# A fused attention and FP4 feed-forward kernel: centring moved to ScalarE, a pipeline two steps deeper, steps that open with the transposes of x and the values product

## The chip, the cores and the metric

One core of a Trainium2 chip runs the whole kernel. The metric is the device time of one execution in microseconds (us). The kernel before takes 2248.44 us, the median of 3 runs (2247.0 to 2250.52). A core has five engines with queues of their own: TensorE (PE), VectorE (DVE), ScalarE (ACT), GpSimd (POOL) and SyncE (SP, which starts the DMA transfers). They meet by semaphores only.

## What is computed

8 sequences of 2048 tokens with 256 features, in float32. A causal attention with one head of 256, a residual and a layer norm, and then a gated feed-forward block whose activations and weights are rounded to FP4 in blocks of 16, again with a residual and a layer norm.

```python
q = (y @ Wq + bq) / 16; k = y @ Wk + bk; v = y @ Wv + bv
w = softmax(where(causal, q @ k.T, -inf))
x = layernorm(y + (w @ v) @ Wo + bo)              # no gain, eps 1e-5

def quant(x):                                     # blocks of 16 along the last dim
    scale = max(max|block| / 6, 1e-12)
    return GRID[searchsorted(MID, |x / scale|)] * sign(x) * scale   # 0 .5 1 1.5 2 3 4 6

gate, up = quant(x) @ quant(w_gate).T, quant(x) @ quant(w_up).T     # 704 columns each
h = silu(gate) * up
out = layernorm(x + quant(h) @ quant(w_down).T)
```

## The kernel before

**Tiles and steps.** A tile is 128 tokens; there are 16 in a sequence and 128 in all. The kernel is one software pipeline: step t, in a loop on every engine, does attention for tile t and later stages for earlier tiles, and the number of steps is 128 + LAG, with LAG = 5. Each engine executes its part of a step in the order in which the code writes it; nothing is reordered. i is the place of tile t in its sequence, and `groups(i)` = i // 4 + 1 is the number of groups of 512 keys that its scores need, so steps grow with i.

**Products.** Every float32 operand of a product is split into a high and a low part of type fp32r, and `three` (L933) issues three matmuls, hi x hi, lo x hi and hi x lo. ScalarE copies the high part out of PSUM (`pT_hi`, `xT_hi`, `v_hi`, `hT_hi`, ...), VectorE subtracts it and writes the low part (`pT_lo`, ...). Wq and Wk are merged into one matrix ahead of the loop, Wv and Wo too, so keys are the transposed y itself (`yT`), held for the whole sequence, and values are y @ wvo.

**A step on TensorE (L1034).** Transposes of the probabilities of tile t-1, groups 0 and 1 (`turn_p`); scores of tile t; a part of the work on the next chunk of 4 tiles (`chunk_work`: two pairs of transposes of y, two pieces of q); products of probabilities and values (`with_v`) in between; values of tile t; the transposes of the quantized x of tile t-2 (L1160); the last group of `with_v`; transposes of h of tile t-4; gate and up product of tile t-2 in two halves; down product of tile t-4. Where the next chunk begins a new sequence, all four parts of its work are done in the step i = 15, since `yT` has room for just one sequence. Scores, values, x and the gate and up halves share the four banks of psS, so the gate and up product waits for exp of tile t.

**VectorE (L711)** takes the maxima of the scores, the exp bias, all low parts, both layer norms (statistics, and centring and scaling at L909 and L914), the residual (L820), the product of silu and up (L737), block maxima, block scales (L747, L750, L754), and for the rounding to FP4 the power of two of each element: a mask of the exponent (L759) and a multiplication and maximum that make the magic number (L765). The order is written out by hand, with a second one for short steps (`short`).

**GpSimd (L434)** divides by the block scale (L421), adds and subtracts the magic number (L441, L443 for x; L462, L467 for h), multiplies by the scale (L447, L427), computes 1/sqrt of the variances as a power (L458, L477), and multiplies y by a vector (L413), whose sum ScalarE takes (L515). That sum is a shift of the scores of each row, which goes into the exp bias.

**ScalarE (L527)** does the copies of high parts, exp over all keys of a tile, and silu. Exp and silu lie in different tables, so it loads a table twice in a step.

**SyncE** loads y one chunk ahead into one of two halves of `y_in`, once the residuals of the chunk that was there are computed (`yb_set`), and stores each finished tile `x2`.

Of the kernel before, what the change touches and what calls it, by code (L numbers as in the profile page):

```python
# [25 lines left out]
F32 = mybir.dt.float32  # L26
# [18 lines left out]
LAG = 5  # L45
# [4 lines left out]
MAGIC = 1.5 * 2.0 ** 22  # L50
EXPONENT = 0x7F800000
# [13 lines left out]
PREP_ATTN = PREP_FIRST_M + 8  # L65
# [8 lines left out]
def program(nc, y, Wq, bq, Wk, bk, Wv, bv, Wo, bo, wg, wu, wd, out):  # L74
    ctx = ExitStack()
    with ctx:
# [8 lines left out]
        wvo_hi, wvo_lo = sb("wvo_hi", [P, KH, H], F32R), sb("wvo_lo", [P, KH, H], F32R)  # L85
# [3 lines left out]
        shift_w = sb("shift_w", [P, H])  # L89
# [4 lines left out]
        minus_half = sb("minus_half", [P, 1])  # L94
# [3 lines left out]
        yT_hi, yT_lo = sb("yT_hi", [P, KH, SEQ], F32R), sb("yT_lo", [P, KH, SEQ], F32R)  # L98
        y_shift = sb("y_shift", [P, H])
        qT_hi, qT_lo = sb("qT_hi", [P, 2, KH, ROWS], F32R), sb("qT_lo", [P, 2, KH, ROWS], F32R)  # L100
        v_hi, v_lo = sb("v_hi", [P, TILES, H], F32R), sb("v_lo", [P, TILES, H], F32R)
        pT_hi, pT_lo = sb("pT_hi", [P, 2, ROWS], F32R), sb("pT_lo", [P, 2, ROWS], F32R)
        probs = sb("probs", [P, 2, SEQ])
        yb = sb("yb", [P, 2, H])
        z1, x1 = sb("z1", [P, H]), sb("x1", [P, 4, H])
        xv, xp = sb("xv", [P, H]), sb("xp", [P, H])
        xq = sb("xq", [P, H])
        xT_hi, xT_lo = sb("xT_hi", [P, H], F32R), sb("xT_lo", [P, H], F32R)
        ffn = sb("ffn", [P, 4, INNER])
        gate, h, hv, hp = (ffn[:, n, :] for n in range(4))  # L110
        hq = sb("hq", [P, 2, 2, HPAD])
        hT_hi, hT_lo = sb("hT_hi", [P, 2, HPAD], F32R), sb("hT_lo", [P, 2, HPAD], F32R)
        z2, x2 = sb("z2", [P, H]), sb("x2", [P, 2, H])
# [7 lines left out]
        st1, mv1, ve1, rstd1 = sb("st1", [P, 6]), sb("mv1", [P, 2]), sb("ve1", [P, 1]), sb("rstd1", [P, 1])  # L121
        st2, mv2, ve2, rstd2 = sb("st2", [P, 6]), sb("mv2", [P, 2]), sb("ve2", [P, 1]), sb("rstd2", [P, 1])
        xamax, xdiv, xinv = (sb(n, [P, H // BLOCK]) for n in ("xamax", "xdiv", "xinv"))
        hamax, hdiv, hinv = (sb(n, [P, INNER // BLOCK]) for n in ("hamax", "hdiv", "hinv"))
# [50 lines left out]
        x1_done = sem("x1_done")  # L175
        x_scale = sem("x_scale")
        x_exponent = sem("x_exponent")
        x_magic = sem("x_magic")
        h_scale = sem("h_scale")
        h_exponent = sem("h_exponent")  # L180
        h_magic = sem("h_magic")
        ln2 = sem("ln2")
        x2_done = sem("x2_done")
        yb_set = sem("yb_set")
        y_shift_set = sem("y_shift_set")
        row_shift_set = sem("row_shift_set")
        rstd1_set = sem("rstd1_set")
        rstd2_set = sem("rstd2_set")
# [20 lines left out]
        raw_d = sb("raw_d", [P, DW])  # L209

        w_magic = sb("w_magic", [P, 2, DW])
# [67 lines left out]

        def exists(tile, end):  # L280

            return tile >= 0 and (end is None or tile < end)

        def chunk_work(t, end=None):

            c, r = t // CHUNK + 1, t % CHUNK
            if not exists(c * CHUNK, end):
                return []  # L290
            work = [("pair", 2 * c), ("pair", 2 * c + 1), ("piece", (c, 0)), ("piece", (c, 1))]
            if c % CHUNKS:
                return [work[r]]
            return work if r == CHUNK - 1 else []

        def short(t):

            return 1 <= t % TILES <= CHUNK
# [8 lines left out]
        def pair_cols(pair):  # L307

            n = pair % (TILES // 2)
            return slice(n * 2 * P, (n + 1) * 2 * P)  # L310
# [20 lines left out]
        def _(sp):  # L331
# [22 lines left out]
            sp.dma_start(raw_d[:, :].rearrange("p (k n) -> p k n", n=INNER),  # L354
# [22 lines left out]
        def _(pool):  # L377
# [5 lines left out]
            pool.memset(hq[:, :, :, :], 0.0).then_inc(consts_set, 1)  # L383
            pool.memset(raw_ones, 1.0).then_inc(consts_set, 1)

            for slot in range(2):
                pool.memset(x2[:, slot, :], 0.0).then_inc(stored[slot], 16)
            pool.memset(wd_hi[:, :, :].bitcast(F32), 0.0).then_inc(consts_set, 1)
            pool.memset(wd_lo[:, :, :].bitcast(F32), 0.0).then_inc(consts_set, 1)
            pool.wait_ge(consts_set, 8)  # L390
# [7 lines left out]
            up, up_magic = raw_gu[:, DW:FW], w_magic[:, 1, :]  # L398
# [9 lines left out]
            def shift_product(it, t):  # L408

                wait(pool, y_loaded[(t // CHUNK) % 2], y_landed(it, t))  # L410

# [817 lines left out]
```

## Time and profile before

| | |
|---|---|
| median of 3 runs | 2248.44 us (2247.0 to 2250.52) |
| profiled execution | 2246.83 us |
| its span, first to last instruction | 2245.0 us |
| mean granted clock of TensorE | 0.977 of full speed |
| busy: TensorE, VectorE | 2085.6 us, 1862.9 us |
| busy: GpSimd, ScalarE | 1415.0 us, 1103.8 us |

The profile is one execution as the hardware profiler recorded it. "Busy" is time in which an engine executes an instruction; matmuls are pipelined and their ends are modelled, so neighbours overlap. The mean of a group of instructions includes what an instruction waits for after it has started. "L914" is line 914 of the kernel before. "128x256 f32<-128x256 f32" is the shape that is written and the shape that is read, partitions by elements. A row of busy times by stretch gives the stretch in us from the start of the span, its length, then the busy us and the number of instructions (x) of PE, of PE's weight loads, of DVE, ACT and POOL, and at the end the granted clock of TensorE (1.00 is 2.4 GHz, 0.50 is 1.2 GHz), the busy share of the DMA engines and GB/s. A row of a timeline gives start, length and the instruction.

### The profile page before, as it was taken

The page shows a single profiled execution, that of the slowest core. Times are in us where ns is not written, and L with a number is a line of the kernel's source. Part 1 is how long each engine was busy: PE and PEld are TensorE (multiplying, and loading weights), DVE is VectorE, ACT ScalarE, POOL GpSimd, SP SyncE. Part 2 cuts the span into 40 slices and gives each one's busy share as a digit, 9 for nine tenths or more (in the row PEclk, how much of TensorE's full clock was granted, in tenths as well). Part 3 has the DMA queues.
Part 4 walks back from the last instruction along what each step waited for, and adds up shares of the span by engine and source line. Part 5 has one row for each costly group of instructions (what it writes and reads, how often), then busy time and mean ns, then how long its engine had stood idle before and what let it go on. Part 6 is the DMA issues. An engine that isn't in the chain of part 4 may idle for free.

```text
span 2245.0 us, 40465 instructions
## 1 busy us (share of the span) xinstructions
PE 2085.6 (93%) x14292; PEld 1958.7 (87%) x14292; DVE 1862.9 (83%) x5043; ACT 1103.8 (49%) x2114; POOL 1415.0 (63%) x1429
## 2 busy tenths in 40 slices
PE   3799998999989999899988999899998999989997
PEld 3689997999888998799988999789998899978997
DVE  7887789887898778987799877988779887898776
ACT  1445454544555545555554554455454554554542
POOL 4476557765577656765567655676556765577556
PEclk7899999999999999999999999999999999999998
DMA  2000000000000000000000000000000000000000
GB/s 76 10 18 18 8 20 17 20 18 8 18 20 18 20 15 11 17 20 18 18 20 8 18 19 15 19 20 9 17 18 19 18 20 8 18 17 20 8 8 15
DMA packets 39178, 39.37 MB, mean 18 GB/s; under 512 B 3521, under 2 KB 38722, under 8 KB 38978
## 3 DMA queue, kind: packets, MB, share of 16 engines
q1 hardware_dynamic: 38978, 36.78, 5.3%
q8 instruction: 116, 1.90, 0.4%
q14 instruction: 84, 0.69, 0.1%
HBM read 19.99 MB, written 16.78 MB: 16 GB/s over the span
## 4 chain that ended last, share of the span: by engine, by line
PE 55%; DVE 26%; POOL 11%; issue 4%; ACT 3%; DMA 0%; SPq 0%; POOLq 0%; DVEq 0%; ACTq 0%
PE psS L935 9%; PE psS L937 9%; PE psS L936 9%; PE psO L935 7%; PE psO L937 6%; PE psO L936 6%; DVE xp L759 3%; POOL hq L427 3%; DVE hamax L741 2%; DVE ffn L737 2%; DVE x L914 2%; PE psA L1070 2%; POOL ffn L462 2%; DVE chunk_max L800 2%; POOL ffn L421 2%
## 5 line engine op out<-in xcount | busy, mean ns | idle before, releaser
L564 ACT ACTIVATE probs<-psS,exp_bias 128x128 f32<-128x128 f32 (+15 forms) x128 | 149.7, 1170 | 579.8 <-DVE exp_bias L812 579.8
L935 PE MATMUL psS<-wgu_hi,xT_hi 128*128 128x352 f32 x1024 | 346.4, 338 | 25.5 <-DVE xT_lo L833 24.5
L935 PE MATMUL psO<-v_hi,pT_hi 128*128 128x256 f32 x1088 | 332.1, 305 | 16.8 <-DVE pT_lo L723 16.7
L936 PE MATMUL psS<-wgu_lo,xT_hi 128*128 128x352 f32 x1024 | 333.2, 325 | 0.0
L937 PE MATMUL psS<-wgu_hi,xT_lo 128*128 128x352 f32 x1024 | 332.9, 325 | 0.0
L937 PE MATMUL psO<-v_hi,pT_lo 128*128 128x256 f32 x1088 | 311.3, 286 | 0.0
L936 PE MATMUL psO<-v_lo,pT_hi 128*128 128x256 f32 x1088 | 310.5, 285 | 0.0
L458 POOL TENSOR_TENSOR rstd<-ve,minus_half 128x1 f32<-128x1 f32 x128 | 94.6, 739 | 268.9 <-DVE ve L848 268.9
L421 POOL TENSOR_TENSOR xv<-x,xinv 128x256 f32<-128x256 f32 x128 | 79.7, 622 | 278.5 <-DVE xinv L754 278.5
L935 PE MATMUL psS<-yT_hi,qT_hi 128*128 128x512 f32 (+3 forms) x640 | 242.8, 379 | 1.6 <-DVE wd_lo L709 1.5
L935 PEld LDWEIGHTS psO<-v_hi,pT_hi 128*128 128x128 f32 x1088 | 210.1, 193 | 28.0 <-DVE pT_lo L723 24.8
L937 PE MATMUL psS<-yT_hi,qT_lo 128*128 128x512 f32 (+3 forms) x640 | 233.5, 365 | 0.0
L936 PE MATMUL psS<-yT_lo,qT_hi 128*128 128x512 f32 (+3 forms) x640 | 231.9, 362 | 0.0
L935 PEld LDWEIGHTS psS<-wgu_hi,xT_hi 128*128 128x128 f32 x1024 | 196.4, 192 | 36.9 <-DVE xT_lo L833 36.6
L462 POOL TENSOR_TENSOR ffn<-ffn 128x704 f32<-128x704 f32 x128 | 219.2, 1712 | 14.2 <-DVE ffn L765 14.2
L935 PE MATMUL psO<-wd_hi,hT_hi 128*128 128x256 f32 x768 | 217.6, 283 | 6.5 <-DVE hT_lo L729 6.4
L467 POOL TENSOR_TENSOR ffn<-ffn 128x704 f32<-128x704 f32 x128 | 218.3, 1706 | 7.1
L800 DVE TENSOR_REDUCE chunk_max<-psS 128x1 f32<-128x512 f32 (+2 forms) x320 | 184.3, 599 | 41.8 <-PE psS L937 22.6
L937 PE MATMUL psO<-wd_hi,hT_lo 128*128 128x256 f32 x768 | 216.6, 282 | 0.0
L936 PE MATMUL psO<-wd_lo,hT_hi 128*128 128x256 f32 x768 | 216.6, 282 | 0.0
L936 PEld LDWEIGHTS psO<-v_lo,pT_hi 128*128 128x128 f32 x1088 | 210.8, 194 | 1.3
L937 PEld LDWEIGHTS psO<-v_hi,pT_lo 128*128 128x128 f32 x1088 | 210.5, 194 | 0.0
(155 smaller groups left out, 6416.3 us busy)
## 6 DMA issues: line engine op xcount, KB each, us to landing
y_in<-in_L_attn_y_all SPq DMA_DIRECT2D x32, 512.0 KB, 3.9
out<-x SPq DMA_DIRECT2D x128, 128.0 KB, 1.7
raw_d<-in_L_ffn_w_down SPq DMA_DIRECT2D x1, 704.0 KB, 7.4
ffn<-in_L_ffn_w_gate SPq DMA_DIRECT2D x1, 640.0 KB, 5.1
ffn<-in_L_ffn_w_up SPq DMA_DIRECT2D x1, 640.0 KB, 6.2
probs<-in_L_attn_Wq SPq DMA_DIRECT2D x1, 256.0 KB
probs<-in_L_attn_Wk SPq DMA_DIRECT2D x1, 256.0 KB
probs<-in_L_attn_Wv SPq DMA_DIRECT2D x1, 256.0 KB
```

Of the source, the lines that this page charges most:

```text
L421: pool.tensor_tensor(blocks(out), blocks(src), spread(inv, n), ALU.mult).then_inc(done, 1)
L427: pool.tensor_tensor(hq[:, tile % 2, :, 0:HALF].rearrange("p a (b k) -> p a b k", k=BLOCK), hp.rearrange("p (a b k) -> p a b k", a=2, k=BL ...
L458: pool.tensor_tensor(rstd2[:, :], ve2[:, :], minus_half[:, :], ALU.pow).then_inc(rstd2_set, 1)
L462: pool.tensor_tensor(hv, hv, hp, ALU.add).then_inc(h_quant, 1)
L467: pool.tensor_tensor(hp, hv, hp, ALU.subtract).then_inc(h_quant, 1)
L564: act.activation(probs[:, t % 2, 0:(i + 1) * P], psS[:, 0:(i + 1) * P], ACT.Exp, bias=exp_bias[:, t % 2:t % 2 + 1], accum_out=row_sum[:, t ...
L737: dve.tensor_tensor(h[:, a * HALF:(a + 1) * HALF], gate[:, a * HALF:(a + 1) * HALF], up_bank(a)[:, 0:HALF], ALU.mult).then_inc(h_done, 1)
L759: dve.tensor_scalar(magic.bitcast(U32), v.bitcast(U32), EXPONENT, None, ALU.bitwise_and).then_inc(done, 1)
L800: dve.tensor_reduce(chunk_max[:, c:c + 1], psS[:, lo:hi], AX.X, ALU.max).then_inc(max_part, 1)
L935: pe.matmul(dst, a_hi, b_hi, start=first, stop=False)
L936: pe.matmul(dst, a_hi, b_lo, start=False, stop=False)
L937: return pe.matmul(dst, a_lo, b_hi, start=False, stop=last)
```

## The change

- **Centring on ScalarE.** VectorE no longer centres and scales x1. ScalarE writes `nx1` = mean - z1 (the negative of the centred value, not yet scaled); the factor 1/sqrt(variance) goes into the block scale of x (`xscale`, one more VectorE operation in place of one of the two former scalings) and into z2, which becomes one scalar_tensor_tensor. For x2, ScalarE centres (`c2`) in one step and scales in the next.
- **Magic numbers.** The exponent mask on VectorE is replaced by Abs with a factor 2^22 on ScalarE, and the multiplication and maximum by a maximum alone, whose output is of type fp32r.
- **One power.** Both variances are brought together in one two-column operation on VectorE (`ve`) and one power on GpSimd (`rstd`), a ring of 8, which is GpSimd's last instruction of a step.
- **Residual** (`yb`) on GpSimd.
- **Shift from two columns.** `wvo` gets 258 columns, the 257th being the shift's vector, the last one zeros. The shift of each row is then a column of the values product. GpSimd's multiplication and ScalarE's sum go.
- **Later stages.** LAG 7. x is divided on GpSimd in step t for tile t-2 (was the end of the step for t-1), its transposes and the gate and up product are those of tile t-3, h is quantized for t-4, transposed and multiplied for t-5, z2 is for t-6, x2 for t-7.
- **Order.** TensorE opens the step with the transposes of x and the values product, ScalarE and VectorE with their high and low parts. There is one order for all steps. VectorE ends with both halves of silu times up, the block maxima and scales of h and x.
- **Rings.** `yT` has 5 chunks, and `v` 17 tiles, so the work on the next chunk is one part a step throughout. Buffers of the preparation are laid over others.

```diff
-LAG = 5
+LAG = 7
+RING = CHUNKS + 1
+V_SLOTS = TILES + 1
+V_COLS = H + 2
+SPREAD = 2.0 ** 22
```

A step on GpSimd:

```diff
+                if has(4):
+                    quant_div(h_quant, it, t - 4, hv, h, hinv[:, :], INNER // BLOCK, h_scale, 4, 4)
+                if has(2):
+                    quant_div(x_quant, it, t - 2, xv[:, :], nx1[:, (t - 2) % 6, :], xinv[:, :], H // BLOCK,
+                              x_scale, 4, 3)
+                if has(0):
+                    residual(it, t)
+                if has(4):
+                    wait(pool, h_magic, after_tile(it, t - 4, more=1))
+                    pool.tensor_tensor(hv, hv, hp.bitcast(F32), ALU.add).then_inc(h_quant, 1)
+                    wait(pool, h_quant, after_tile(it, t - 4, 4, 2))
+                    pool.tensor_tensor(hp.bitcast(F32), hv, hp.bitcast(F32), ALU.subtract).then_inc(h_quant, 1)
+                    h_times_scale(it, t - 4)
...
+                if has(1) or has(6):
+
+                    wait(pool, var_set, t)
+                    pool.tensor_tensor(rstd[:, t % 8, :], ve[:, :], minus_half[:, :], ALU.pow).then_inc(rstd_set, 1)
```

A step on ScalarE:

```diff
+                def size_of(quant, tile, dst, src, done):
+
+                    wait(act, quant, after_tile(it, tile, 4, 1))
+                    act.activation(dst, src, ACT.Abs, scale=SPREAD).then_inc(done, 1)
+
+                if has(3):
+                    wait(act, turned_x, after_tile(it, t - 3, more=1))
+                    act.activation(xT_hi[:, :], x_bank[:, 0:H], ACT.Copy).then_inc(xT_hi_set, 1)
+                if has(0):
+                    wait(act, v_done, after_tile(it, t, more=1))
+                    act.activation(row_shift[:, t % 2:t % 2 + 1], value_bank[:, H:H + 1], ACT.Identity,
+                                   bias=shift_b[:, :]).then_inc(row_shift_set, 1)
...
                 copy_p(0)
                 copy_p(1)
+                if has(4):
+                    size_of(h_quant, t - 4, hp.bitcast(F32), hv, h_abs)
...
                 if has(2):
+                    size_of(x_quant, t - 2, xp[:, :].bitcast(F32), xv[:, :], x_abs)
...
+                if has(6):
+
+                    wait(act, ln2, after_tile(it, t - 6, 3, 3))
+                    act.activation(c2[:, t % 2, :], nz2[:, :], ACT.Identity, scale=-1.0, bias=mv2[:, 0:1]).then_inc(c2_set, 1)
+                if has(7):
+
+                    wait(act, rstd_set, t - 1)
+                    wait(act, c2_set, after_tile(it, t - 7, more=1))
+                    wait(act, stored[(t - 7) % 2], 16 * ((t - 7) // 2 + 1))
+                    act.activation(x2[:, (t - 7) % 2, :], c2[:, (t - 7) % 2, :], ACT.Identity,
+                                   scale=rstd2(t - 7)).then_inc(x2_done, 1)
...
+                if has(1):
+
+                    wait(act, ln1, after_tile(it, t - 1, 4, 4))
+                    act.activation(nx1[:, (t - 1) % 6, :], z1[:, :], ACT.Identity, scale=-1.0,
+                                   bias=mv1[:, 0:1]).then_inc(nx1_set, 1)
```

A step on VectorE:

```diff
-                def exponents(done, quant, tile, v, magic):
-
-                    wait(dve, quant, after_tile(it, tile, 4, 1))
-                    dve.tensor_scalar(magic.bitcast(U32), v.bitcast(U32), EXPONENT, None,
-                                      ALU.bitwise_and).then_inc(done, 1)
...
-                    dve.tensor_scalar(magic, magic, MAGIC, MAGIC, ALU.mult, ALU.max).then_inc(done, 1)
+                def magics(done, size, tile, magic):
+
+                    wait(dve, size, after_tile(it, tile, more=1))
+                    dve.tensor_scalar(magic, magic.bitcast(F32), 1.5 * SPREAD, None, ALU.max).then_inc(done, 1)
...
                         dve.tensor_reduce(chunk_max[:, c:c + 1], psS[:, lo:hi], AX.X, ALU.max).then_inc(max_part, 1)
+                        if c == 0 and groups(i) > 1:
+                            h_magics()
...
+                if has(2):
+                    magics(x_magic, x_abs, t - 2, xp[:, :])
...
+                    wait(dve, rstd_set, t)
+                    wait(dve, x_quant, after_tile(it, t - 3, 4, 4))
+                    dve.tensor_scalar(xscale[:, (t - 1) % 2, :], xsize[:, :], rstd1(t - 1), -1.0 / NUDGE,
+                                      ALU.mult, ALU.mult).then_inc(x_scale, 1)
```

A step on TensorE:

```diff
+                if has(3):
+
+                    wait(pe, x_quant, after_tile(it, t - 3, 4, 4))
+                    wait(pe, h_done, after_tile(it, t - 4, 2, 2))
+                    for k in range(KH):
+                        mm = pe.transpose(x_bank[:, k * P:(k + 1) * P], xq[:, (t - 3) % 2, k * P:(k + 1) * P], ident[:, :])
+                    mm.then_inc(turned_x, 1)
+                if has(0):
+
+                    if has(4):
+                        wait(pe, silu_done, after_tile(it, t - 4, 2, 2))
...
+                    mm.then_inc(v_done, 1)
                 turn_p(0, last_a)
                 turn_p(1, last_b)
                 if has(0):
                     scores()
+                for kind, which in chunk_work(t, end):
+                    if t > 0:
+                        before = chunk_work(t - 1)[0]
+                        wait(pe, work_split(before[0]), work_counted(it, *before))
+                    do_work(it, kind, which)
                 if n > 1:
                     with_v(0)
                 turn_p(2, (pT_lo_set, after_group(it, tp, 1)))
                 if n > 2:
                     with_v(1)
                 turn_p(3, (pT_lo_set, after_group(it, tp, 2)))
                 if n > 3:
                     with_v(2)
-                if not last_first:
-                    with_v(n - 1)
+                with_v(n - 1)
```

## Rows read from the trace of the kernel before

**Rows 1.** The page, busy time of each engine over the whole span.
```profile
PE 2085.6 (93%) x14292; PEld 1958.7 (87%) x14292; DVE 1862.9 (83%) x5043; ACT 1103.8 (49%) x2114; POOL 1415.0 (63%) x1429
```

**Rows 2.** Busy time by stretch: i = 1, 2, 3-4, 5-6, 8, 0, last steps.
```profile
867.40:878.00 10.60, 9.69 (x73) 9.24 (x73) 10.39 (x26) 6.93 (x15) 6.68 (x8) 1.00 0.04 14
878.00:894.00 16.00, 13.06 (x80) 12.12 (x79) 14.63 (x38) 7.13 (x15) 10.98 (x11) 0.89 0.03 10
894.00:925.50 31.50, 26.37 (x172) 24.40 (x171) 30.76 (x77) 14.91 (x30) 21.95 (x22) 0.95 0.09 26
925.50:957.20 31.70, 28.02 (x195) 25.92 (x194) 28.24 (x74) 15.78 (x32) 24.84 (x24) 1.00 0.03 9
...
972.30:988.70 16.40, 15.78 (x113) 14.84 (x112) 14.56 (x45) 8.48 (x16) 10.95 (x12) 1.00 0.03 9
...
1121.60:1137.90 16.30, 16.30 (x134) 16.22 (x133) 13.38 (x40) 8.90 (x18) 11.22 (x12) 1.00 0.04 10
...
2199.20:2245.00 45.80, 32.67 (x217) 31.00 (x215) 27.70 (x77) 8.34 (x18) 27.47 (x26) 0.87 0.05 15
```

**Rows 3.** Timeline of TensorE: start, length, then the matmul (256, 128 and 352 columns).
```profile
819.77 0.28 PE L937 MATMUL psO<-v_hi,pT_lo 128*128 128x256 f32 x1
819.89 0.49 PE L1095 MATMUL psA<-ident,hq 128*128 128x128 f32 x3
820.21 0.49 PE L1095 MATMUL psB<-ident,hq 128*128 128x128 f32 x3
...
820.86 0.32 PE L937 MATMUL psS<-wgu_hi,xT_lo 128*128 128x352 f32 x1
821.02 0.32 PE L935 MATMUL psS<-wgu_hi,xT_hi 128*128 128x352 f32 x1
```

**Rows 4.** TensorE's waits: who, for whom, total us, times, longest.
```profile
PE psS L1160 <- POOL xq L447: 62.5, 24, 4.9
```

**Rows 5.** VectorE by line: busy us, mean ns, then idle before and its releaser.
```profile
L914 DVE TENSOR_SCALAR x<-z,mv,rstd 128x256 f32<-128x256 f32 x128 | 105.5, 824 | 83.5 <-POOL rstd L477 83.5
L759 DVE TENSOR_SCALAR ffn<-ffn 128x704 uint32<-128x704 uint32 x128 | 87.7, 685 | 4.8 <-POOL ffn L421 4.7
L759 DVE TENSOR_SCALAR xp<-xv 128x256 uint32<-128x256 uint32 x128 | 86.1, 673 | 0.7 <-POOL xv L421 0.7
L820 DVE TENSOR_TENSOR yb<-y_in,vbias 128x256 f32<-128x256 f32 x128 | 85.6, 669 | 0.0
```

**Rows 6.** GpSimd by line, the same columns.
```profile
L462 POOL TENSOR_TENSOR ffn<-ffn 128x704 f32<-128x704 f32 x128 | 219.2, 1712 | 14.2 <-DVE ffn L765 14.2
...
L427 POOL TENSOR_TENSOR hq<-ffn,hscale 128x704 f32<-128x704 f32 x128 | 180.3, 1408 | 12.9
...
L458 POOL TENSOR_TENSOR rstd<-ve,minus_half 128x1 f32<-128x1 f32 x128 | 94.6, 739 | 268.9 <-DVE ve L848 268.9
L441 POOL TENSOR_TENSOR xv<-xv,xp 128x256 f32<-128x256 f32 x128 | 94.1, 735 | 96.7 <-DVE xp L765 96.7
...
L421 POOL TENSOR_TENSOR xv<-x,xinv 128x256 f32<-128x256 f32 x128 | 79.7, 622 | 278.5 <-DVE xinv L754 278.5
```

**Rows 7.** Timeline of VectorE in i = 2, from the maximum to the exp bias.
```profile
882.96 0.49 DVE L800 TENSOR_REDUCE chunk_max<-psS 128x1 f32<-128x384 f32 x1
...
883.89 0.26 DVE L812 TENSOR_SCALAR exp_bias<-neg_max,row_shift 128x1 f32<-128x1 f32 x1
```

**Rows 8.** Timeline of GpSimd and VectorE in i = 3.
```profile
895.30 1.70 POOL L467 TENSOR_TENSOR ffn<-ffn 128x704 f32<-128x704 f32 x1
...
895.48 1.67 DVE L759 TENSOR_SCALAR xp<-xv 128x256 uint32<-128x256 uint32 x1
```

**Rows 9.** ScalarE by line, the columns of rows 5.
```profile
L552 ACT ACT_TABLE_LOAD x126 | 161.7, 1283 | 2.3
...
L564 ACT ACTIVATE probs<-psS,exp_bias 128x128 f32<-128x128 f32 (+15 forms) x128 | 149.7, 1170 | 579.8 <-DVE exp_bias L812 579.8
...
L515 ACT ACTIVATE y_shift<-y_shift,shift_b 128x256 f32<-128x256 f32 x128 | 65.8, 514 | 42.8 <-POOL y_shift L413 42.8
```

More of the change, by code:

```diff
@@ L290, in chunk_work @@
                 return []
[L291 to L298, printed above, removed]
+            return [[("pair", 2 * c), ("pair", 2 * c + 1), ("piece", (c, 0)), ("piece", (c, 1))][r]]
         def work_counted(it, kind, which):
@@ L444, in step @@
+                    wait(pool, turned_x, after_tile(it, t - 4, more=1))
+                    wait(pool, x_scale, after_tile(it, t - 2, 4, 4))
                     wait(pool, x_quant, after_tile(it, t - 2, 4, 3))
-                    wait(pool, turned_x, after_tile(it, t - 3, more=1))
-                    pool.tensor_tensor(blocks(xq[:, :]), blocks(xp[:, :]), spread(xscale[:, t % 2, :], H // BLOCK),
-                                       ALU.mult).then_inc(x_quant, 1)
-                if has(4) and short(t - 1):
-                    h_times_scale(it, t - 4)
@@ L697, in _ @@
             assert count[0] == PREP_GU
[L698 removed]
+            w_scales(down, 0, SIXTH / NUDGE)
             rest_of_work(0, *first_work[2])
@@ L874, in step @@
-                for item in work[0:1] if len(work) == 1 else work[2:3]:
+                if not (has(0) and groups(i) > 1):
+                    h_magics()
+                if has(6):
+                    wait(dve, ln2, after_tile(it, t - 6, 3, 2))
+                    dve.bn_aggr(mv2, st2[:, :]).then_inc(ln2, 1)
+                rest_of_p(2)
+                rest_of_p(3)
+                if has(2):
+                    magics(x_magic, x_abs, t - 2, xp[:, :])
+                for item in work:
@@ L875, in step @@
                     rest_of_work(it, *item)
-                if late and has(3):
-                    exponents(h_exponent, h_quant, t - 3, hv, hp)
                 if has(1):
@@ L883, in step @@
                     wait(dve, pv_group, after_group(it, t, 0))
-                    wait(dve, ln1, after_tile(it, t - 1, 5, 1))
+                    wait(dve, yb_set, after_tile(it, t - 1, more=1))
+                    wait(dve, nx1_set, after_tile(it, t - 2, more=1))
+                    wait(dve, ln1, after_tile(it, t - 1, 4, 1))
                     dve.scalar_tensor_tensor(out=z1[:, :], in0=psO[:, 0:H], scalar=row_inv[:, :],
                                              in1=yb[:, (t - 1) % 2, :], op0=ALU.mult, op1=ALU.add).then_inc(ln1, 1)
-                if late and has(3):
-                    magics(h_magic, h_exponent, t - 3, hp)
@@ L1173, in step @@
                     turn_h(1)
-                next_chunk(3)
-                if has(2):
-                    wait(pe, xT_lo_set, after_tile(it, t - 2, more=1))
+                if has(3):
+                    wait(pe, xT_lo_set, after_tile(it, t - 3, more=1))
                     if has(0):
```

439 lines of the change are left out of this document (164 added, 275 removed).

## The prediction

> **What bounds the kernel now.** I read four views in this order. First the page: in a span of 2245.0 us TensorE is busy for 93%, VectorE for 83%, GpSimd 63%, ScalarE 49% [rows 1]. On average TensorE is the bound, but an average over steps of different sizes hides the answer. So second, busy times step by step, cut at the end of each down product [rows 2]. I name a step by the place i, in its sequence, of the tile whose scores it computes. Step i = 0 shows TensorE busy for all of its 16.30 us, and i = 10 to 15 look the same (seven such steps): nothing but less TensorE work could shorten them. The steps i = 2 to 6 are different. i = 2 takes 16.00 us with TensorE busy for 13.06 and VectorE for 14.63; i = 3 and 4 together take 31.50 with TensorE 26.37 and VectorE 30.76.
>
> Third, what a step's TensorE work takes when nothing holds it up. "Busy" runs to each matmul's modelled end and hides gaps of up to some 0.2 us, so I go by the starts: 0.16 apart for 352 columns, 0.12 for 256, 0.32 for three transposes, so 0.11 each [rows 3]; on that line 512 columns take 0.23 (an estimate). Every step has 24 gate and up matmuls (3.84), 18 of the down product (2.16), 6 of the values (0.72), 2 transposes of x and 6 of h (0.88): 7.6 us. To this come the scores (6 matmuls for each full group of 512 keys, 1.38, and a last group of 0.7 to 1.4), 0.47 for each key tile of the tile before (a transpose and three matmuls), and work on the next chunk (0.44 for a pair of transposes, 1.4 for a piece of q). This gives floors of 9.3, 11.1, 11.9, 12.0, 12.5, 14.3, 15.1, 15.2 for i = 1 to 8, and 16.3 for i = 0, which is what i = 0 measures, so I trust the count. Against rows 2 a sequence loses 1.3 (i = 1), 4.9 (2), 7.6 (3 and 4), 4.9 (5 and 6) and 1.2 (8), in all 19.9 us. Over 8 sequences that is 159 us, the most that removing stalls can give.
>
> Fourth, who makes TensorE wait: its transposes of x wait 62.5 us for GpSimd's xq, the longest of its waits [rows 4]. GpSimd in turn waits 278.5 us for VectorE's xinv [rows 6]. So it is VectorE's in-order queue that sets the short steps.
>
> **VectorE.** Each step it loses the centring of x1 (0.824), the exponent masks of h and x (0.685, 0.673) and the residual (0.669) [rows 5], 2.85 us, and the scaling of x2, an addition of epsilon and a 44-wide scaling, for which I put 0.8 (an estimate: x2 is 256 wide as x1's, at half its mean since it seldom meets GpSimd, and the two small ones at 0.2). From 1862.9/128 = 14.6 us a step it goes to 10.9 [rows 1]. Neighbouring instructions overlap in the timeline (the exp bias starts 0.93 after the maximum, with 0.49 + 0.26 and two between [rows 7]), so its real need is rather 9 to 10. That is below every floor but that of i = 1.
>
> Much of what is lost was waiting for GpSimd: a mask of 256 columns took 1.67 us where a GpSimd instruction of 1.70 had begun 0.18 earlier [rows 8]. The magic of x stays, now while GpSimd adds and subtracts h: I charge 0.3 to 1.7 a step on VectorE (one such instruction) and take 1.5. The magic of h comes when GpSimd has at most a residual to do: 0 to 0.8, taken as 0.1.
>
> The Trainium skill (SBUF — State Buffer, Who interferes with whom) states that a VectorE instruction in a two-port mode and a GpSimd instruction exclude each other for the whole instruction. By that rule the trace agrees, with the 1.67 just shown, and it speaks against the place of x's magic; whether the new output type of the magics changes the mode, no row here shows.
>
> **ScalarE.** It loses the shift sum (0.514 and its accumulator). It gains a copy of one column, four 256-wide activations from SBUF (0.514 each, as the shift sum) and Abs over 704 columns: between 0.514 (256 columns) and 1.17 (the mean exp, 1088 columns), on the line between them 0.87 [rows 9]. Net 0.87 + 3 x 0.514, about +2.4: in i = 2, 7.13 becomes 9.5 [rows 2], below 11.1. Its order matters more. In i = 2, counted from the end of the gate and up products, exp starts at 5.6; Abs of x, a piece of q, c2, x2, two copies of h, a table load of 1.28 [rows 9], two silus, x1 and a second table load follow, some 7.5 us at about 0.45 an activation, so it is free at 13.1, and the copy of the next xT_hi is wanted at 13.4. The fit is close, and silu comes 0.6 late for VectorE's tail. I charge 0.3 us in i = 2 to 4, 0.2 in 5, 6 and 8.
>
> **GpSimd.** The shift product is replaced by the residual, the same kind and size; of two powers one goes (at most 0.74). 1415.0/128 = 11.1 a step becomes about 10.4 [rows 1, 6]. It is below 11.1, but tied in a new ring: maximum of the scores and magic of h on VectorE, then on GpSimd three operations on h (1.71 + 1.71 + 1.41) and three on x (0.735 + 0.735 + 0.62) with 0.08 between dependent ones, 7.2 us to xq [rows 6]. TensorE opens its next step with xq. For i = 2: down 2.16, x 0.22, values 0.72, transposes 0.22, scores 1.07, so the scores end at 4.4; to the exp bias 1.2 [rows 7], magic 0.5, so GpSimd starts at 6.1 and xq is there at 13.3. TensorE wants it at 11.1 + 2.15 = 13.2: cost 0.1. i = 3: the same sum gives 13.95 against 14.0, nothing. From i = 4 on the magic follows the first of several maxima, so it comes earlier; nothing. i = 1: 12.8 against 11.4, cost 1.4 to 1.6. VectorE waits at its end for GpSimd's power (14.0 in i = 2), needs 1.4 for its head (xT_lo, v_lo, z2, pT_lo) and is ready at 15.6, where the next scores end at 15.5: 0.1 again.
>
> **TensorE.** Two more value columns are 768 x 2 columns at 0.12/256, under 1 us in all. The transposes of x and the values used to stand ahead of the last group of pT and v; now nothing does. In i = 12 and 13 that group needs exp, its copy and its remainder, some 4.1 us after the scores, and TensorE has 3.8 of work: 0.3 to 0.4 each, 0.7 a sequence. The works on the next chunk move from i = 15 to 12 to 15, the same sum. On the sync queue the loads wait for the residual as before; it now runs ahead of h's arithmetic on GpSimd, with most of a step to land in: nothing.
>
> **Sum.** i = 1 to 6 and 8 take 10.60 + 16.00 + 31.50 + 31.70 + 16.40 = 106.2 [rows 2]. After: 10.9 + (11.1 + 0.5) + (11.9 + 0.3) + (12.0 + 0.3) + (12.5 + 0.2) + (14.3 + 0.2) + (15.2 + 0.2) = 89.6, so 16.6 less. Back come 0.7 (i = 12, 13) and 0.9, half of one drop of the granted clock: i = 2 shows 0.89 over 16 us, so 3.5 us at 1.2 instead of 2.4 GHz, costing 1.7; a wait of 1.5 us ahead of i = 2 may or may not bring it back. That leaves 15.0 a sequence. The first one fills and differs, so 7.6 of them: 114 us. Against it, the pipeline is two steps deeper: the steps after the last tile take 45.8 us now (the last row of [rows 2]), two more cost between nothing (the work is the same) and 17 (twice the 8.5 that a late one takes); I take 10, and 1 for the preparation. 2245 - 114 + 11 = 2142 us of span. The median of the runs is 2248.4, 3.4 above the profiled span: **2146 us**.
>
> **The rivals.**
> (1) Forecast, all queues nearly fit under TensorE: 2120 to 2170. Chance 0.57.
> (2) The ring turns slower. If in i = 1 to 6 h's magic also waits for GpSimd (0.8), ScalarE's chain comes out 1 us longer and the clock drops stay, these steps cost 1.5 to 2 us more each: 10 a sequence, 80 us, 2170 to 2235, middle 2220. For it: three chains end within 0.5 us of TensorE in i = 2 and 3. Against it: from i = 4 on there is some 1 us of slack. 0.24.
> (3) All stalls go and the deeper pipeline costs nothing: 2248 - 159 = 2090; down to there from 2120. 0.10.
> (4) Slower: VectorE ends every step with a wait for GpSimd's last instruction, and GpSimd's work waits for a magic in the middle of VectorE's next. No step is shorter than that ring R. The seven steps of 106.2 us lose from R = 106.2/7 = 15.2 on; I work out 11.2 to 11.6. It would need two or three instructions of 1.7 held up one behind the other. At R = 16.5: 7 x 1.3 x 8 = 73 more, and the tail: 2330. 0.06.
> (5) VectorE isn't what the short steps wait for, and the time stays: 0.03. Against it: busy 30.76 of 31.50 us in i = 3 and 4.
>
> The Trainium skill (Perfetto Trace Analysis, Optimizing Scalar/DVE Operations) warns that moving work between VectorE and GpSimd might not help, because they share a port. Here that is the residual alone; no row separates it, and in the sum nothing hangs on it.
>
> Range: 2105 to 2215, the upper part for (2). About 0.2% (4.5 us) is what a measurement can tell. Faster 0.91, same 0.03, slower 0.06.
>
> **What would show it.** Steps i = 2 to 5 at 11.5 to 13 us with TensorE busy throughout; VectorE's busy time near 1400 us (10.9 x 128), ScalarE's near 1410, GpSimd's near 1330; TensorE's waits for xq left around i = 1 only, some 1.5 us each; x's magic with a mean over 1 us. Wrong would be: i = 2 to 6 all of one length above the floors (the ring), waits for exp or pT_lo of more than 1 us in i = 12 and 13, or a tail above 65 us.

## The result and the profile after

The changed kernel takes 2175.86 us (median of 4 runs, 2174.91 to 2175.99), the kernel before beside it 2248.35: a ratio of 0.9676, 95% interval 0.9659 to 0.9693. It is faster by 72.5 us. The forecast was 2146, with a range of 2105 to 2215.

Busy time of each engine, the page of the changed kernel (before: [rows 1]):

```profile
span 2173.1 us, 40518 instructions
...
PE 2060.7 (95%) x14296; PEld 1935.8 (89%) x14296; DVE 1670.4 (77%) x4153; ACT 1341.8 (62%) x2623; POOL 1331.1 (61%) x1309
```

Busy times by stretch of the changed kernel, the steps of [rows 2] in their order (i = 1, 2, 3 and 4, 5 and 6, 8, 0, and all that follows the last tile's scores), then a whole sequence:

```profile
1091.00:1102.50 11.50, 10.00 (x73) 9.22 (x72) 10.85 (x28) 8.77 (x19) 8.90 (x8) 1.00 0.04 14
1102.50:1115.20 12.70, 11.86 (x79) 10.72 (x78) 11.88 (x31) 9.07 (x19) 10.29 (x11) 1.00 0.03 10
1115.20:1142.10 26.90, 25.10 (x173) 22.92 (x172) 24.57 (x61) 18.64 (x38) 21.53 (x22) 1.00 0.10 31
1142.10:1170.00 27.90, 27.31 (x193) 25.81 (x193) 24.29 (x63) 19.54 (x40) 20.34 (x20) 1.00 0.03 10
1185.10:1200.40 15.30, 15.30 (x114) 14.79 (x113) 12.38 (x33) 10.34 (x20) 10.18 (x10) 1.00 0.03 10
1333.50:1350.60 17.10, 16.65 (x133) 16.23 (x132) 12.21 (x33) 10.79 (x22) 10.22 (x10) 1.00 0.03 9
2112.20:2173.10 60.90, 41.28 (x265) 39.01 (x263) 32.45 (x78) 19.60 (x43) 33.97 (x30) 0.87 0.05 16
1073.90:1333.50 259.60, 253.65 (x1778) 238.86 (x1777) 202.99 (x513) 168.01 (x328) 163.58 (x160) 1.00 0.05 17
```

The gain is where it was looked for: the seven steps i = 1 to 6 and 8 went from 106.2 to 94.3 us. It is smaller than the 16.6 of the sum. VectorE is also still busy for 24.57 of 26.90 us in i = 3 and 4, where the prediction gave it 10.9 a step, 21.8 for the two.

TensorE's waits in the changed kernel (waiting line, for whom, total us, times, longest):

```profile
PE psO L875 <- DVE pT_lo L721: 21.4, 35, 2.0
PE psO L875 <- DVE hT_lo L727: 19.0, 39, 5.3
PE psS L1063 <- POOL late L473: 14.2, 24, 3.5
PE psS L875 <- ACT probs L555: 12.5, 30, 1.0
```

The wait for xq (here `late`, L473) fell from the 62.5 us of [rows 4] to 14.2, and that for xT_lo from 24.5 to 1.5. Those for pT_lo (16.7 before), hT_lo (6.4) and exp (2.0) have grown, so four waits of like size are left.

What VectorE does with its time, by line, as in [rows 5]:

```profile
L864 DVE TENSOR_SCALAR xscale<-xsize,rstd 128x16 f32<-128x16 f32 x128 | 160.1, 1251 | 0.0
...
L746 DVE TENSOR_SCALAR xp<-xp 128x256 fp32r<-128x256 f32 x128 | 93.1, 728 | 68.7 <-ACT xp L536 68.5
...
L857 DVE TENSOR_SCALAR xsize<-xamax 128x16 f32<-128x16 f32 x128 | 14.0, 110 | 0.1
```

The costliest instruction of VectorE in a step writes 16 numbers per partition: xscale takes 1.25 us. xsize, of the same kind and width but with constants alone, takes 0.11. The timeline of the changed kernel at the seam between i = 3 and i = 4, GpSimd's row first, then VectorE's, shows why:

```profile
1129.37 1.39 POOL L434 TENSOR_TENSOR ffn<-ffn,hinv 128x704 f32<-128x704 f32 x1
```
```profile
1129.35 0.25 DVE L861 RECIPROCAL xinv<-xsize 128x16 f32<-128x16 f32 x1
1129.52 1.27 DVE L864 TENSOR_SCALAR xscale<-xsize,rstd 128x16 f32<-128x16 f32 x1
1130.71 0.41 DVE L755 TENSOR_TENSOR xT_lo<-psS,xT_hi 128x256 fp32r<-128x256 f32 x1
...
1134.11 0.26 DVE L793 TENSOR_SCALAR exp_bias<-neg_max,row_shift 128x1 f32<-128x1 f32 x1
...
1135.62 1.54 DVE L746 TENSOR_SCALAR xp<-xp 128x256 fp32r<-128x256 f32 x1 [1.17 <-ACT xp L536]
```

VectorE releases hinv, GpSimd starts at once to divide h by it, for 1.39 us, and the next tensor_scalar of VectorE is shut out until that is done. Nearly every step ends in this way (128 xscales have a mean of 1.25 us), and xT_lo, v_lo, z2, pT_lo, the maxima and the exp bias of the next step queue behind it.

### The profile page after: what moved, and what is told of

Same layout as the page of the kernel before. It is cut to its first block, busy times and chain, and to the rows that moved or that the text cites. A ratio compares the mean times of both kernels' runs of the same rounds, so it can differ in the third digit from the quotient of the medians.

```text
span 2173.1 us, 40518 instructions
## 1 busy us (share of the span) xinstructions
PE 2060.7 (95%) x14296; PEld 1935.8 (89%) x14296; DVE 1670.4 (77%) x4153; ACT 1341.8 (62%) x2623; POOL 1331.1 (61%) x1309
## 4 chain that ended last, share of the span: by engine, by line
PE 72%; DVE 17%; issue 5%; POOL 3%; ACT 2%; DMA 0%; SPq 0%; DVEq 0%; POOLq 0%; ACTq 0%
PE psS L875 12%; PE psS L877 12%; PE psS L876 12%; PE psO L875 8%; PE psO L877 7%; PE psO L876 7%; PE psA L1017 2%; PE psB L1017 2%; DVE xscale L864 2%; DVE pT_lo L721 2%; DVE chunk_max L779 2%; PE psA L1043 1%; PE psB L1043 1%; PE psC L875 1%; DVE ffn L735 1%
## 5 line engine op out<-in xcount | busy, mean ns | idle before, releaser
L434 POOL TENSOR_TENSOR ffn<-ffn,hinv 128x704 f32<-128x704 f32 x128 | 178.1, 1391 | 329.8 <-DVE hinv L853 327.3
L875 PE MATMUL psS<-wgu_hi,xT_hi 128*128 128x352 f32 x1024 | 340.2, 332 | 14.0 <-ACT probs L555 12.5
L875 PE MATMUL psO<-v_hi,pT_hi 128*128 128x256 f32 x1088 | 324.5, 298 | 21.4 <-DVE pT_lo L721 21.4
L735 DVE TENSOR_TENSOR ffn<-ffn,psS 128x352 f32<-128x352 f32 x256 | 129.3, 517 | 142.4 <-PE psS L877 80.0
L721 DVE TENSOR_TENSOR pT_lo<-psA,pT_hi 128x512 fp32r<-128x512 f32 (+1 forms) x192 | 118.3, 616 | 133.2 <-ACT pT_hi L519 133.2
L779 DVE TENSOR_REDUCE chunk_max<-psS 128x1 f32<-128x512 f32 (+2 forms) x320 | 190.8, 600 | 28.1 <-PE psS L1007 14.4
```

The source lines that it names most:

```text
L434: pool.tensor_tensor(blocks(out), blocks(src), spread(inv, n), ALU.mult).then_inc(done, 1)
L721: dve.tensor_tensor(pT_lo[:, slot, 0:w], psAB(g)[:, 0:w], pT_hi[:, slot, 0:w].bitcast(F32), ALU.subtract).then_inc(pT_lo_set, 1)
L735: dve.tensor_tensor(h[:, a * HALF:(a + 1) * HALF], gate[:, a * HALF:(a + 1) * HALF], up_bank(a)[:, 0:HALF], ALU.mult).then_inc(h_done, 1)
L779: dve.tensor_reduce(chunk_max[:, c:c + 1], psS[:, lo:hi], AX.X, ALU.max).then_inc(max_part, 1)
L875: pe.matmul(dst, a_hi, b_hi, start=first, stop=False)
```

## The experiments

Theory A: the steps still stalled (i = 0 to 5) wait for VectorE, and on VectorE for xscale, which GpSimd shuts out. Rivals: the ring is GpSimd's 7.2 us of arithmetic (B); ScalarE's chain (E); or GpSimd's load (D). Times are medians, with the ratio to the kernel before and its 95% interval. The changed kernel stands at 2175.9 (0.9676).

**Experiment 1, xscale moved.** The instruction leaves the end of the step and stands in the next, ahead of the magic of h.

```diff
                 def h_magics():
+                    if has(2):
+                        wait(dve, rstd_set, t - 1)
+                        wait(dve, x_quant, after_tile(it, t - 4, 4, 4))
+                        dve.tensor_scalar(xscale[:, t % 2, :], xsize[:, :], rstd1(t - 2), -1.0 / NUDGE,
+                                          ALU.mult, ALU.mult).then_inc(x_scale, 1)
                     if has(4):
                         magics(h_magic, h_abs, t - 4, hp)
...
-                    dve.tensor_scalar(xscale[:, (t - 1) % 2, :], xsize[:, :], rstd1(t - 1), -1.0 / NUDGE,
-                                      ALU.mult, ALU.mult).then_inc(x_scale, 1)
```

> The changed kernel (2175.9 us) with one instruction moved: the 16-wide scaling xscale on VectorE stands in the next step, just ahead of the magic of h, when GpSimd waits for that magic, and no more at the end of the step, where GpSimd starts to divide h. Theory A (xscale is shut out for GpSimd's whole instruction, 1.27 us against 0.14, and so VectorE's head and with it exp bias and exp come 1.1 us late in i = 0 to 5): xscale's mean falls to 0.1 to 0.3, the steps i = 1 to 5 shorten by 0.5 to 1.1 us each, i = 0 by 0.6, 2136 to 2152 us. Rival B (the ring is GpSimd's 7.2 us of arithmetic and ScalarE's chain, and xscale's wait lies beside them): xscale's mean falls all the same, steps i = 1 to 5 keep 11.5, 12.7, 12.8, 14.0, 13.6, and the time stays within 5 us of 2176.

2154.8 us (0.9587; 0.9571 to 0.9603). The row of xscale:

```profile
L774 DVE TENSOR_SCALAR xscale<-xsize,rstd 128x16 f32<-128x16 f32 x128 | 29.6, 231 | 0.0
```

Moving 16 numbers per partition to another place gave 21 us. The steps i = 0 to 5 take 16.8, 11.3, 12.2, 12.4, 13.5, 13.2 instead of 17.1, 11.5, 12.7, 12.8, 14.0, 13.6 us. Theory A holds against B, but only half: of 1.0 us on VectorE (1.25 less 0.23), 0.2 to 0.5 reached each step. The time lies 3 us above the range of A: something else came next.

**Experiment 2, the magic of x moved too.** To experiment 1 comes: Abs of x ahead of exp on ScalarE, the magic of x between xscale and the magic of h on VectorE. (The lines that go at the old places are not shown.)

```diff
                     size_of(h_quant, t - 4, hp.bitcast(F32), hv, h_abs)
+                if has(2):
+                    size_of(x_quant, t - 2, xp[:, :].bitcast(F32), xv[:, :], x_abs)
...
+                    if has(2):
+                        magics(x_magic, x_abs, t - 2, xp[:, :])
                     if has(4):
                         magics(h_magic, h_abs, t - 4, hp)
```

> As the kernel with xscale moved, and the magic of x too: ScalarE takes Abs of x ahead of exp, and VectorE makes the magic of x between xscale and the magic of h, so all three two-port instructions of VectorE lie where GpSimd is idle. Theory A: x's magic falls from a mean of about 0.8 us to 0.3, the remainder of h ahead of the down product comes earlier, the down product's waits (19 us) mostly go: 5 to 15 us below the kernel with xscale alone moved, some 2125 to 2145. Rival C (the down product waits for ScalarE's copies of h behind c2 and x2, or exp now comes later by the 0.4 of Abs): no gain over it, or up to 5 us lost.

2154.1 us (0.9582; 0.9568 to 0.9596): no gain over experiment 1, outside A's range and inside C's. The magic of x fell from 0.82 to 0.287 us as expected, and the down product's waits for hT_lo from 18.2 to 8.9. But TensorE's waits, to be compared with the changed kernel's above, now are:

```profile
PE psS L1064 <- POOL late L473: 26.1, 24, 2.7
PE psO L876 <- DVE pT_lo L721: 14.1, 27, 1.7
PE psO L876 <- DVE hT_lo L727: 8.9, 3, 5.0
```

So there is no gain, as rival C has it, though not for C's reason: the wait for xq, 14.4 us in experiment 1, is 26.1 here. The magic of x now stands ahead of the magic of h, with which GpSimd's work to xq begins. That is the chain of the prediction's GpSimd part. The run doesn't separate what the magic of x costs at its old place from what it costs at the new one; experiments 5 and 6 come back to it.

**Experiments 3, 4 and 7, one part undone at a time.** The residual back on VectorE behind the exp bias; the centring of x1 back on VectorE; the exponent masks back on VectorE, with the multiplication ahead of the maximum, and Abs off ScalarE.

```diff
+                    dve.tensor_tensor(yb[:, t % 2, :], y_in[:, t % (2 * CHUNK), :], vbias[:, :], ALU.add).then_inc(yb_set, 1)
```
```diff
+                    dve.tensor_scalar(nx1[:, (t - 1) % 6, :], z1[:, :], mv1[:, 0:1], -1.0,
+                                      ALU.subtract, ALU.mult).then_inc(nx1_set, 1)
```
```diff
+                        exponents(h_abs, h_quant, t - 4, hv, hp)
                         magics(h_magic, h_abs, t - 4, hp)
...
+                    exponents(x_abs, x_quant, t - 2, xv[:, :], xp[:, :])
                     magics(x_magic, x_abs, t - 2, xp[:, :])
```

> The changed kernel with one part undone: the residual is on VectorE again, behind the exp bias, and GpSimd has 0.73 us less a step. Theory A (VectorE's queue is still what short steps wait for, and the residual meets GpSimd's addition to h there): the residual takes 0.42 to 1.7 us, steps i = 1 to 5 and some 0 lengthen by 0.4 to 1.5 us, 2185 to 2220 us. Rival D (GpSimd's load is what holds the ring): 2165 to 2176.

> The changed kernel with the centring of x1 (not the scaling) back on VectorE, ahead of the addition of epsilon, and off ScalarE. Theory A: it takes 0.4 to 1.8 us, since GpSimd works on h and x then, and comes ahead of silu times up; steps i = 1 to 5 lengthen by 0.4 to 1.5 us each: 2185 to 2225 us. Rival E (ScalarE's chain of silu, centring and table load is the near bound in short steps, so 0.5 us off it helps): 2160 to 2176.

> The changed kernel (2175.9 us) with one part undone: the exponents of h and x are masked on VectorE again (a mask and then a multiplication and maximum) and Abs leaves ScalarE, which has 1.2 us less. Theory A (VectorE's queue sets the short steps, and what is put there meets GpSimd): 0.8 us a step where GpSimd is idle, up to 2.7 where it is not, i = 1 to 6 longer by 0.8 to 2 us: 2200 to 2245 us. Rival E (ScalarE's chain is the near bound): at most 2180.

Measured: residual 2182.6 us (0.9711; 0.9696 to 0.9725), 6.7 slower; centring 2184.4 (0.9719; 0.9705 to 0.9734), 8.5 slower; masks 2200.3 (0.9781; 0.9767 to 0.9796), 24.5 slower. The first and second fall a little short of the ranges expected, the third lies at its lower end; all three go the way of A, and D and E, as what alone sets the steps, are out: less work on GpSimd or ScalarE, put on VectorE, costs. The residual is the dearest single instruction on VectorE (0.860 us) and costs the step least; VectorE's idle time ahead of the magic of x, where it waits for ScalarE's Abs, takes up part of it (68.5 us in the changed kernel, 24.3 here). Together the three are worth some 40 of the 72.5 us, if they add up. The deeper stages, the single power, the shift's column and the rings were not undone one by one, so the other 32 us are not divided among them.

**Experiment b1, one part done alone in the kernel before.** Abs on ScalarE in place of both masks, the magic as one maximum; order and stages of before.

```diff
-                if has(2):
-                    exponents(x_exponent, x_quant, t - 2, xv[:, :], xp[:, :])
...
+                if has(2):
+                    size_of(x_quant, t - 2, xp[:, :].bitcast(F32), xv[:, :], x_exponent)
                 copy_p(0)
                 copy_p(1)
...
+                if has(3) and not late:
+                    size_of(h_quant, t - 3, hp.bitcast(F32), hv, h_exponent)
                 copy_p(2)
```

> The kernel before (2248.4 us) with one part of the change alone: Abs on ScalarE in place of the two exponent masks on VectorE, and the magic as one maximum. Theory A (the short steps were bound by VectorE's queue, so what leaves it comes off them one for one): the masks cost 0.685 + 0.673 us a step as a mean and 1.67 + 1.04 in i = 2 and 3; i = 2 to 6 shorten by 1.3 to 2.5 us each, 2170 to 2205 us. Rival H (the change works by its order and deeper stages, and the masks hid behind waits): 2230 to 2250.

2289.9 us (1.0188; 1.0171 to 1.0205): slower by 43, against both theories. The same exchange that gains 24.5 us in the new order loses 43 in the old one. Two things show in its trace; no run separates them. First, on VectorE (row one and three) and GpSimd (row two) in its i = 4:

```profile
1204.93 1.44 DVE L760 TENSOR_SCALAR hscale<-hamax 128x44 f32<-128x44 f32 x1
```
```profile
1204.62 1.71 POOL L469 TENSOR_TENSOR ffn<-ffn 128x704 f32<-128x704 f32 x1
```
```profile
1213.09 0.69 DVE L692 TENSOR_TENSOR yT_lo<-psC,yT_hi 128x512 fp32r<-128x512 f32 x1 [1.56 <-ACT yT_hi L507]
```

The mask of x is gone, but its wait is not: the next tensor_scalar in the queue, 44 wide and 0.18 us long when free, takes 1.44 behind the same GpSimd instruction that held the mask for 1.67 in [rows 8]. Of the 174 us of masks (87.7 + 86.1 in [rows 5]) VectorE's busy time lost 60; the 44-wide scaling took 0.54 as a mean for 0.18 before, and the scaling of x2 0.77 for 0.54. TensorE's wait for xq is unchanged, 62.9 us for 62.5.

Second, each Abs waits for GpSimd's division and stands ahead of copies in ScalarE's queue, that of x ahead of the first copies of the probabilities (b1 first, then the row of before for the second):

```profile
ACT xp L559 <- POOL xv L423: 283.0, 113, 4.6
```
```profile
DVE pT_lo L736 <- ACT pT_hi L543: 146.8, 71, 2.9
```
```profile
DVE pT_lo L723 <- ACT pT_hi L541: 83.5, 71, 1.8
```

Behind Abs of h, in the row of VectorE above, it is yT_hi that comes late. On TensorE the waits for pT_lo rose from 16.7 to 33.2 us, those for hT_lo from 6.4 to 21.2 and those for yT_lo from 8.5 to 12.2, 35 of the 43 us together; part of them lies in i = 12 to 14, which had no such wait before. This speaks for ScalarE's queue as the way of most of the loss. Where I put Abs is my choice here, so this run doesn't say that no place in the old order would gain.

**Experiments 5 and 6, the magics ahead of the first maximum.** Experiment 5 is 1 and experiment 6 is 2 with this edit:

```diff
+                h_magics()
                 if has(0):
...
-                        if c == 0 and groups(i) > 1:
-                            h_magics()
...
-                if not (has(0) and groups(i) > 1):
-                    h_magics()
```

> As the kernel with xscale moved (2154.8 us), and xscale and the magic of h stand ahead of the first score maximum in every step, where they followed it, and in i = 0 to 3 even followed the exp bias. Theory F (what is left in i = 1 to 3 is a ring through the scores: GpSimd's arithmetic to xq, the transposes of x, values and scores on TensorE, maximum and bias on VectorE, magic, GpSimd again): the magic of h leaves that ring, the wait of 14.4 us for xq goes, i = 1 to 3 shorten by 0.4 to 1 us each, 2133 to 2148 us. Rival G (the ring is GpSimd's own load of 10.3 us and the wait for VectorE's hinv, or ScalarE): i = 1 to 3 keep 11.3, 12.2 and 12.4, within 4 us of 2154.8; exp bias may even come 0.4 us later and cost up to 10 us.

> The same early place for xscale, the magic of x and the magic of h, with Abs of x ahead of exp on ScalarE. Theory F: the waits for xq, 26.1 us with both magics behind the maximum, fall below 10, x's magic keeps its 0.29 us, and waits for hT_lo stay gone: 2125 to 2142 us, the best of these kernels. Rival G: within 4 us of 2154.

2154.1 us (0.9575; 0.9559 to 0.9591) and 2147.3 (0.9546; 0.9532 to 0.9561). Both lie above the ranges of theory F, and experiment 5 keeps the time of experiment 1. Theory F, the ring through the scores, is right in that the waits for xq mostly go, from 14.4 to 6.8 us and from 26.1 to 4.4. Its price was wrong: exp takes their place (from 4.1 to 13.9 us and from 7.8 to 20.4). Between 5 and 6 the move of the magic of x, with its Abs, gains the 6.8 us that it did not gain between 1 and 2. In experiment 6 the steps i = 1 to 4 take 12.0, 11.9, 12.2, 12.5 us (experiment 2: 10.6, 12.6, 13.1, 13.2), and its first wait is:

```profile
PE psS L873 <- ACT probs L557: 20.4, 30, 1.8
```

**Experiments 8, 9 and 10, where the transposes of x stand.** Experiment 8: the changed kernel with them (and xT_hi, xT_lo) behind the last transposes of the probabilities. 10: the same in experiment 6. 9: experiment 6 with them just ahead of the scores.

```diff
                 turn_p(3, (pT_lo_set, after_group(it, tp, 2)))
+                if has(3):
+                    wait(pe, x_quant, after_tile(it, t - 3, 4, 4))
...
+                    mm.then_inc(turned_x, 1)
```

> The changed kernel with the transposes of x back behind the last transposes of the probabilities (and xT_hi and xT_lo behind the copies and remainders of these), instead of at the opening of the step. If the opening place is what took away the 24.5 us of waits for xT_lo that the kernel before had, they return in short steps: 2180 to 2200 us. If it costs more than it gives, because TensorE's step can't begin before xq is there (14.2 us of waits), these go and the time is 2155 to 2172 us. I expect the first, with 0.6.

> The same 2147.3 us kernel with the transposes of x behind the last transposes of the probabilities, where moving them alone took the changed kernel from 2175.9 to 2157.0. If the two gains are of one cause (VectorE's head is too long), they overlap: 2138 to 2150 us. If they are independent they add up: 2126 to 2134. I expect the first, with waits for xT_lo of 30 us or more.

> As the kernel with all three small VectorE operations early and Abs of x ahead of exp (2147.3 us), and the transposes of x stand between those of the probabilities and the scores; xT_hi goes behind the first copies on ScalarE, xT_lo behind the first score maximum on VectorE (behind the exp bias where there is only one). Theory K (opening the step with x puts xT_hi and xT_lo at the head of two queues, ahead of v_lo, pT_lo and the magics, which all come 0.3 us sooner without it): the waits for exp, 20.4 us, halve, 2132 to 2142 us. Rival: xT_lo now comes late for the gate product in i = 1 to 3, 2145 to 2155.

2157.0 us (0.9587; 0.9573 to 0.9602), 2174.9 (0.9677; 0.9662 to 0.9691) and 2158.4 (0.9605; 0.9591 to 0.9619). Experiment 8 went against my expectation: the place that the change gives the transposes of x costs 19 us. The waits for xT_lo return, 39.8 us for 1.5, but those for xq, hT_lo and exp fall from 45.7 together to 8.1. With those for pT_lo (16.7 for 21.4) the waits are only 4 us less in sum; TensorE's busy time is 14.4 less (2046.3 for 2060.7), and why stays open. With the early magics the same move loses 27.6 us (53.5 of waits for xT_lo), and the middle place 11 (the waits for exp, which theory K halves, rise from 20.4 to 31.7). Both are slower than any range that I gave. So, at the places tried, the two gains can't be had together. That opening with x was bad only because VectorE's head was already too long would fit experiments 1, 8 and 10; no run shows it by itself.

**Experiment 11, exp sooner.** Experiment 6 with z2's statistics behind the exp bias.

```diff
-                    dve.bn_stats(st2[:, :], nz2[:, :]).then_inc(ln2, 1)
                 if has(0):
                     wait(dve, max_merged, after_tile(it, t, more=1))
...
                 work = chunk_work(t, end)
+                if has(6):
+                    wait(dve, ln2, after_tile(it, t - 6, 3, 1))
+                    dve.bn_stats(st2[:, :], nz2[:, :]).then_inc(ln2, 1)
```

> The fastest kernel so far (2147.3 us: xscale and both magics ahead of the first score maximum, Abs of x ahead of exp) with one instruction moved: the statistics of z2 on VectorE (0.42 us) stand behind the exp bias instead of ahead of it. Theory L (exp is now what comes last in the short steps, 20.4 us of waits in 30 steps, and it comes 0.25 us sooner): 30 to 45 steps shorten by 0.2 to 0.3 us, 2136 to 2142 us, and the waits for exp fall to about 13 us. Rival M (VectorE or GpSimd's ring behind it takes the gain back at once): 2144 to 2149 us.

2139.1 us (0.9503; 0.9487 to 0.9519), as L expects; the waits for exp fall to 14.0. This is the fastest kernel here, 37 us below the changed one, with the same arithmetic, no engine relieved, and four instructions of VectorE and one of ScalarE in other places.

## Why the prediction was right, and where its sum was off

**The bound.** That the whole gain lies in i = 1 to 6 and 8, and that steps i = 7 and 10 on have no room, was right; the floors from starts of matmuls held (14.4 measured in i = 6 for 14.3, 15.3 in i = 8 for 15.2). "It is VectorE's in-order queue that sets the short steps" was half right. Experiments 3, 4 and 7 bear it out in the new order. Experiment b1 shows that in the old order VectorE's load alone was not what counted: 60 us less of it, and the kernel is slower, with Abs in ScalarE's way. Whether the masks alone, with Abs at a better place, would have gained there stays open.

**The steps.** The sum had 89.6 us for the seven steps; they take 94.3: i = 1 11.5 for 10.9, 2 12.7 for 11.6, 3 and 4 26.9 for 24.5, 5 and 6 27.9 for 27.2, 8 15.3 for 15.4. And i = 0, for which I had no term, takes 17.1 in place of 16.3. The step that failed is in GpSimd's part: "VectorE waits at its end for GpSimd's power (14.0 in i = 2), needs 1.4 for its head (xT_lo, v_lo, z2, pT_lo) and is ready at 15.6". That leaves 0.2 between the power and the head. The wait at the end is not for the power: at the seam shown it had ended at 1129.25, ahead of xscale's start. xscale is held 1.0 us by the division of h that VectorE's own hinv has just released. I had counted xscale as one 16-wide scaling for another, and charged GpSimd's hold to the magic of x (1.5) and a little to that of h (0.1). The magic of x is 0.73 as a mean; its removal to where GpSimd waits gained nothing in experiment 2 and 6.8 us between 5 and 6. Experiment 1 prices xscale at 21 us. A second term was too small: that TensorE opens its step with the transposes of x, for which the sum has the wait for xq alone, 0.1 us in i = 2 and some 1.5 in i = 1. Experiment 8 prices that place at 19 us in the changed kernel. The sum lacks 5.5 us a sequence, some 44 in all. No run has both moved without the early magics, so the two prices may overlap.

The Trainium skill (SBUF — State Buffer, Who interferes with whom) says that whoever issues first gets the pair for the whole instruction, whatever its shape. The trace agrees from 16 columns on: xscale took 1.25 us behind the division for 0.23 in experiment 1, and the magic of x, 256 columns, 1.54 at 1135.62 for 0.287 in experiment 2. Instructions of one column were not held, as the last section shows.

**VectorE's 10.9 us a step** measured 13.0 (1670.4/128). xscale is 130 us more than in experiment 1 (160.1 for 29.6), the magic of x 56 more than at 0.29, together some two thirds of the excess of 275 us. ScalarE's 1410 came out at 1341.8 (in part since Abs took 0.795 and 0.408 where I had 0.87 and 0.514), GpSimd's 1330 at 1331.1.

**TensorE.** i = 12 and 13 wait for the last pT_lo, 0.48 and 0.61 us by the starts of matmuls, 1.1 where I had 0.7 for both. The half clock, 0.9 a sequence, did not come: the granted clock is 1.00 in all the stretches of i = 1 to 8, as the waits of 1.5 us did not come either (0.2 to 0.7, several to a step in i = 1, 2 and 4).

**A sequence** fell by 10.9 us where I had 15.0: 4.7 more in the seven steps and 0.8 in i = 0, less 0.9 of clock and 0.5 elsewhere. The one that I had read is also 0.5 longer than the mean, 270.0. So 15.0 x 7.6 = 114 us stand against the 76 that lie between the sixth step and the last tile.

**The ends.** The tail grew by 15.1 us (45.8 to 60.9), inside the 0 to 17 but above the 10. The filling, where I expected nothing, gave 11.1 back: the down product of the sixth step ends at 117.1 us instead of 128.2. That fits a deeper pipeline, whose first six steps hold one gate and up product and one down product fewer; no run shows it alone. The ends together cost 4, not 11. 76 + 11 - 15 = 72, the difference of the spans. That the time came within 30 us of the forecast is in part luck: the gain of the steps was 38 us too high, and the 11 of the filling, for which there was no reason in the sum, made up some of it.

**The rivals.** The time, 2175.9, is 6 us outside the forecast's own band (1) and inside that of (2), 2170 to 2235, at its lower end. Of (2)'s reasons neither h's magic (0.513 us as a mean, not held) nor the clock came. VectorE does wait for ScalarE's silu, 59.3 us in all, 0.46 a step, near the 0.6 of the prediction; no run prices that. What came in place of (2)'s reasons is the held xscale. The trace and experiments 3, 4 and 7 speak against (5). A ring as in (4) would give steps of one length. They are 12.7, 12.8, 14.0, 13.6 and 14.4 in i = 2 to 6, all below 15.2, and the last is at its floor. Of the signs given, the waits around i = 1 only, VectorE near 1400 us (1670.4) and a mean of the magic of x over 1 us (0.73) did not come; the tail stayed below 65.

## What to carry to other kernels

A tensor_scalar of VectorE that starts just after the instruction that wakes GpSimd can pay for GpSimd's whole instruction, here with as few as 16 columns. Put such instructions where GpSimd waits for VectorE, and look in a profile by line for small ones with a mean above a microsecond. Taking one of them out can hand its wait to the next, as in experiment b1, so read what is next before you price the removal. When a wait moves and the time doesn't (experiments 2 and 5), several chains end close together: move on to the one that now waits.

## What the runs showed of the hardware

A tensor_scalar of VectorE from SBUF to SBUF is held by a running GpSimd instruction also at 16 columns (1.25 us as a mean, 0.23 in experiment 1) and at 44 (1.44 in b1, 0.18 before). One of a single column is not (the additions of epsilon before took at most 0.16, 120 of 256 with GpSimd busy). One of two columns is held at times: 0.36 us as a mean where GpSimd was running, up to 1.26, and 0.16 where it was not. A maximum whose output is fp32r took 0.513 us for 704 columns; the multiplication and maximum to float32 before took 0.517. On ScalarE, Abs with constants took 0.408 us for 256 columns and 0.795 for 704, and the centring, whose bias is a column, 0.504 for 256:

```profile
L536 ACT ACTIVATE ffn<-ffn 128x704 f32<-128x704 f32 x128 | 101.8, 795 | 9.8 <-POOL ffn L434 8.3
...
L585 ACT ACTIVATE nx<-z,moments 128x256 f32<-128x256 f32 x128 | 64.5, 504 | 5.0 <-DVE moments L828 5.0
...
L536 ACT ACTIVATE xp<-xv 128x256 f32<-128x256 f32 x128 | 52.2, 408 | 0.0
```
